# Last sample in two halves, first integer product on integers with a split input, and 33 unread products

**Profile.** How to read it: one execution, slowest core, us unless ns; L and a number is a source line. 1 busy time by engine, 2 the same in 40 slices (tenths; PEclk the granted TensorE clock), 3 DMA queues, 4 the chain that set the end, 5 groups by cost and what they waited for, 6 DMA issues and landing times.

```text
span 630.8 us, 8557 instructions
## 1 busy us (share of the span) xinstructions
PE 573.4 (91%) x2315; PEld 349.4 (55%) x2315; DVE 526.5 (83%) x1657; ACT 519.0 (82%) x1046; POOL 384.5 (61%) x461
## 2 busy tenths in 40 slices
PE   4689999999999999999999999999999977667984
PEld 2246656655655655556655566656555545345674
DVE  7886878778678678889889777769999999999994
ACT  3879899899899899998899996679999999942342
POOL 6434654743753753988735758777786947542466
PEclk9889999999999999999999999999999997798996
DMA  9200000010000010000000000000000000000003
GB/s 266 74 1 2 1 20 1 1 30 1 0 22 0 2 30 1 0 6 1 2 0 1 1 2 1 1 0 2 2 0 2 1 2 0 17 2 17 1 1 100
DMA packets 13103, 9.63 MB, mean 15 GB/s; under 512 B 960, under 2 KB 11648, under 8 KB 13056
## 3 DMA queue, kind: packets, MB, share of 16 engines
q1 hardware_dynamic: 13056, 9.09, 5.0%
HBM read 6.99 MB, written 2.10 MB: 14 GB/s over the span
## 4 chain that ended last, share of the span: by engine, by line
PE 59%; DVE 23%; ACT 7%; POOL 6%; issue 4%; DMA 1%; POOLq 0%; SPq 0%; DVEq 0%; ACTq 0%
PE bank L966 14%; PE bank L903 8%; PE bank L921 4%; PE bank L955 4%; PE bank L957 4%; PE bank L956 4%; PE bank L938 4%; PE bank L1062 3%; PE bank L931 3%; PE bank L926 3%; PE bank L1071 3%; PE bank L1041 2%; DVE res L1246 2%; DVE qx L1563 2%; DVE rT L1630 1%
## 5 line engine op out<-in xcount | busy, mean ns | idle before, releaser
L955 PE MATMUL bank<-x1h,w1h 128*128 128x512 f32 x128 | 85.0, 664 | 2.5 <-DVE x1l L1395 1.6
L333 POOL TENSOR_SCALAR ve<-mv 128x4 f32<-128x4 f32 x32 | 18.1, 564 | 100.7 <-DVE mv L1382 100.4
L966 PE MATMUL bank<-rT,iT 128*128 128x512 f32 x128 | 65.4, 593 | 0.0
L966 PE MATMUL bank<-hS,iT 128*128 128x512 f32 x128 | 65.4, 593 | 0.0
L1125 PE MATMUL bank<-wguT,xT 128*128 128x352 f32 x128 | 50.0, 528 | 11.4 <-ACT xT L811 7.3
L1362 DVE BATCH_NORM_STATS2 st<-bank 128x6 f32<-128x128 f32 x128 | 28.4, 284 | 31.6 <-PE bank L903 31.6
L574 ACT ACTIVATE hS<-bank,vb_sb 128x512 f32<-128x512 f32 x64 | 43.8, 687 | 13.0 <-PE bank L957 12.7
L957 PE MATMUL bank<-x1h,w1l 128*128 128x512 f32 x128 | 50.6, 396 | 0.0
L956 PE MATMUL bank<-x1l,w1h 128*128 128x512 f32 x128 | 50.3, 393 | 0.0
L574 ACT ACTIVATE rT<-bank,vb_sb 128x512 f32<-128x512 f32 x64 | 44.0, 688 | 4.9 <-PE bank L957 4.8
L1125 PEld LDWEIGHTS bank<-wguT,xT 128*128 128x128 f32 x128 | 26.0, 219 | 27.4 <-ACT xT L811 8.8
(11 more groups left out here) (256 smaller groups left out, 1808.4 us busy)
## 6 DMA issues: line engine op xcount, KB each, us to landing
res<-in_x SPq DMA_DIRECT2D x8, 256.0 KB, 4.7
iT<-in_w SPq DMA_DIRECT2D x8, 256.0 KB, 2.8
out_x<-res SPq DMA_DIRECT2D x8, 256.0 KB, 2.3
iT<-in_wa SPq DMA_DIRECT2D x4, 193.5 KB, 3.1
q_sb<-in_q SPq DMA_DIRECT2D x2, 256.0 KB, 5.1
s_sb<-in_s SPq DMA_DIRECT2D x2, 256.0 KB, 5.6
iT<-in_wo SPq DMA_DIRECT2D x4, 64.0 KB, 1.9
wgu_sb<-in_wgu SPq DMA_DIRECT2D x2, 128.0 KB, 5.2
```

The costliest lines, as they stand in the source:

```text
L955: pe.matmul(bank[c % 2][:], hi, x1h[n % 2][:], start=True, stop=False)
L966: mm = pe.matmul(bank[2][:], w2s[n // NB % 2][:, c * P:(c + 1) * P], hq4[c][:], start=(c == 0), stop=(c == K - 1))
```

**Starting point.**

- time, median of 3 runs: 631.24 us (630.68 to 632.88)
- the profiled execution's own time; its span: 632.63 us; 630.8 us
- TensorE busy, share of the span: 573.4 us, 91%
- VectorE busy: 526.5 us, 83%
- ScalarE busy: 519.0 us, 82%
- GpSimd busy: 384.5 us, 61%
- chain that ended last, by engine: PE 59%, DVE 23%, ACT 7%, POOL 6%, issue 4%

**Reference program.**

```python
x = x + _layernorm(_L0_attn_ref(_layernorm(x)))  # 4 layers: linear attention, then 128 -> 512 -> 128 with gelu
x = x + _layernorm(_L0_ffn_ref(_layernorm(x)))   # integer weights
x = x + _layernorm(_L1_attn_ref(_layernorm(x)))  # two gates, linear recurrence along the tokens
x = x + _layernorm(_L1_ffn_ref(_layernorm(x)))   # FP4 rounding of inputs and weights
...
# in _L0_ffn_ref: G = H = 128, so one scale for each of the 512 columns of w1
w1 = _dequant(fc1_q, fc1_scales, G)     # (q - 128) * scale
y = jax.nn.silu(hf @ w1 + fc1_bias)
w2 = _dequant(fc2_q, fc2_scales, G)
z = y @ w2 + fc2_bias
...
# in _L1_ffn_ref: blocks of 16 are rounded to a grid of 8 values, scaled by the block's peak
gate = fp4_linear(x, w_gate)            # 128 -> 352
y = fp4_linear(x, w_up)
return fp4_linear(jax.nn.silu(gate) * y, w_down)   # 352 -> 128
```

**Patch.**

1. The last sample's hidden rounding, transposes, copies, down product, squares, add and store are done in two halves of 256 tokens (`part`: number 7 is the first half, 8 the second).
2. `fc1` multiplies by the unscaled integers (q - 128) in float32r; its input is split in a high and a low float32r part, so it is two products; the scales go into `silu_y`'s activation. New calls: `split_h` (8, GpSimd) and `rest_h` (6 on VectorE, 2 on GpSimd). GpSimd's scaling of w1f and the load of the broadcast scales are gone.
3. `keep_busy` adds 33 fp32 products of 128 x 128 by 128 x 256, in ten places of TensorE's list, into a bank that the call behind it writes.
4. The lists of calls of all engines from step 17 to 21 on and the bank tables are written anew. On VectorE, whole-sample calls change thus: statistics (`stats_a`, `_1`, `_2`, `_3`) 3 more, `rest_h` 6 new, `scale_h` 1 more, `copy_z` 3 fewer, `copy_q` 2 fewer, `rescale_x` 1 fewer, `rescale_h` one half more.

```diff
+        def part(n):
+            return (n, 0, C) if n < NB - 1 else (NB - 1, (n - NB + 1) * 2, (n - NB + 1) * 2 + 2)
...
+            def split_h(n):
...
+                pool.tensor_copy(x1h[n % 2][:], hT[n % 2][:]).then_inc(s["hh_ready"], 1)
+            def rest_h(n, **by):
+                pool.wait_ge(s["hh_ready"], n + 1)
+                after(pool, by)
+                pool.tensor_tensor(x1l[n % 2][:], hT[n % 2][:], x1h[n % 2][:].bitcast(F32), ALU.subtract)\
+                    .then_inc(s["hl_ready"], 1)
...
-                act.activation(y[n % 2][:, k, :], bank[B_F[n][k]][:], ACT.Silu, bias=vec_sb[:, 2 + k:3 + k])\
+                act.activation(y[n % 2][:, k, :], bank[B_F[n][k]][:], ACT.Silu, bias=vec_sb[:, 2 + k:3 + k],
+                               scale=vec_sb[:, 8 + k:9 + k])\
                    .then_inc(s["silu_done"], 1)
...
+            def keep_busy(times, b, **by):
+                freed(by)
+                for _ in range(times):
+                    pe.matmul(bank[b][:, 0:2 * P], ident[:], w2f[:, 0:2, :].rearrange("p k d -> p (k d)"), start=True, stop=True)
...
-                pe.matmul(bank[B_F[n][k]][:], w1f[:, k * P:(k + 1) * P], hT[n % 2][:], start=True, stop=True)\
-                  .then_inc(s["h1_done"], 1)
+                w = w1f[:, k * P:(k + 1) * P]
+                pe.matmul(bank[B_F[n][k]][:], w, x1h[n % 2][:], start=True, stop=False)
+                pe.matmul(bank[B_F[n][k]][:], w, x1l[n % 2][:], start=False, stop=True).then_inc(s["h1_done"], 1)
...
             def down_o(n, **by):
...
-                for c in range(C):
+                m, a, b = part(n)
+                for c in range(a, b):
...
+            keep_busy(4, 6, xT_ready=5); gate_r(4, xT_ready=5); gate_i(4, zT_ready=6); turn_z(5, s_added=1)
+            turn_s(2, r_done=4); turn_h(7, r_done=5); keep_busy(4, 6, hT_ready=8); turn_q(0, hT_ready=8)
...
+            turn_hq(2, 2, sg_done=18); keep_busy(7, 3, hb_done=17); turn_s(6, hb_done=17)
...
+            gate_up(7, 3, hb_done=30); down_o(6, t_ready=21); turn_hq(7, 0, hb_done=32); turn_hq(7, 1, sg_done=32)
+            turn_hq(7, 2, t_ready=22); keep_busy(1, 3, t_ready=24); down_o(7, t_ready=24); turn_hq(8, 0, t_ready=23)
+            turn_hq(8, 1, hb_done=31); turn_hq(8, 2, t_ready=25); keep_busy(1, 1, t_ready=27); down_o(8, t_ready=27)
```

More of the change, by code:

```diff
@@ L39, with sandwich @@
 LAST = STEPS - NB
[L40 to L58, removed]
+B_A = (4, 6, 4, 5, 7, 5, 5, 3)
+B_H = (6, 4, 5, 7, 5, 7, 6, 6)
+B_F = ((0, 1, 5, 1), (0, 1, 2, 1), (2, 1, 7, 6), (7, 4, 1, 6), (1, 6, 5, 6), (5, 1, 4, 1), (3, 2, 7, 1), (2, 3, 7, 6))
+B_Z = (6, 6, 2, 7, 6, 5, 3, 6)
+B_Y = (6, 2, 2, 5, 6, 7, 2, 6)
+B_E = (7, 1, 5, 0, 6, 1, 0, 1)
+B_R = (7, 1, 2, 0, 6, 1, 2, 1)
+B_I = (1, 7, 5, 6, 5, 7, 0, 0)
+B_S = (7, 2, 0, 0, 6, 7, 3, 7)
+B_Q = (6, 4, 6, 7, 2, 7, 1, 4)
+B_G = ((6, 5, 4, 5), (4, 7, 0, 7), (6, 3, 0, 5), (1, 2, 0, 3), (5, 5, 1, 6), (7, 2, 7, 4), (1, 3, 6, 2), (4, 5, 7, 1))
+B_U = ((3, 1, 6, 3), (3, 2, 5, 4), (0, 5, 3, 2), (3, 5, 6, 1), (3, 2, 4, 2), (4, 6, 1, 2), (2, 4, 5, 1), (3, 1, 0, 3))
+B_T = ((4, 7, 4), (6, 1, 7), (4, 6, 5), (3, 2, 3), (3, 1, 1), (1, 5, 4), (2, 7, 2), (3, 1, 3), (1, 0, 1))
+B_O = (4, 7, 5, 2, 6, 4, 2, 3, 1)
+B_W = (2, 6, 5)
+B_V = 4
+def sandwich(nc, x, wa, wo, w1, w2, vb, wri, vecs, q1, q2, s2, wgu, wd, out):
     with ExitStack() as ctx:
@@ L212, in spread, with hidden, per_block @@
             return t[:, 0:blocks].unsqueeze(2).broadcast_to([P, blocks, QB])
+        def part(n):
+            return (n, 0, C) if n < NB - 1 else (NB - 1, (n - NB + 1) * 2, (n - NB + 1) * 2 + 2)
+        def hidden(t, n):
+            _, a, b = part(n)
+            return t[:, a * INNER:b * INNER]
+        def per_block(t, n):
+            _, a, b = part(n)
+            return t[:, a * HB:b * HB]
         def vec(n, col):
@@ L260, in _ @@
                 sp.dma_start(wos, wo[i]).then_inc(s["wo_in"], 16)
[L262 to L265, removed]
+            for n in range(NB + 1):
+                m, a, b = part(n)
+                sp.wait_ge(s["o_added"], n + 1)
+                sp.dma_start(out[m, a * P:b * P].rearrange("(c p) d -> p c d", p=P),
+                             tok(row(res, m))[:, a:b, :]).then_inc(s["out_sent"], 16)
+            sp.wait_ge(s["out_sent"], 16 * (NB + 1))
         @block.gpsimd
@@ L344, in weight @@
                 if k == 0:
-                    pool.wait_ge(s["ffn_in"], 64)
+                    pool.wait_ge(s["ffn_in"], 48)
                     ins = pool.tensor_scalar(w1f[:], q1_sb[:], -128.0, None, ALU.add)
                 elif k == 1:
-                    pool.wait_ge(s["w1f_step"], 1)
-                    ins = pool.tensor_tensor(w1f[:], w1f[:], s1_sb[:], ALU.mult)
+                    ins = pool.tensor_scalar(w2f[:], q2_sb[:], -128.0, None, ALU.add)
                 elif k == 2:
-                    ins = pool.tensor_scalar(w2f[:], q2_sb[:], -128.0, None, ALU.add)
-                elif k == 3:
-                    pool.wait_ge(s["w1f_step"], 3)
+                    pool.wait_ge(s["w1f_step"], 2)
                     ins = pool.tensor_tensor(w2f[:], w2f[:], s2_sb[:], ALU.mult)
@@ L433, in inv_o @@
                 pool.wait_ge(s["sqo_done"], n + 1)
-                rsqrt(veo[:, n, :], rso[:, n, :], *mean_sq(n, acco, mvo, summed), EPS).then_inc(s["rso_ready"], 1)
+                m, a, b = part(n)
+                src, scale = mean_sq(m, acco, mvo, summed)
+                step(pool.tensor_scalar(veo[:, m, a:b], src[:, a:b], scale, EPS, ALU.mult, ALU.add))
+                pool.tensor_tensor(rso[:, m, a:b], veo[:, m, a:b], nhalf[:, 0:b - a], ALU.pow).then_inc(s["rso_ready"], 1)
+            def split_h(n):
+                pool.wait_ge(s["hT_ready"], n + 1)
+                if n < 2:
+                    pool.wait_ge(s["h_done"], (STEPS - 1 + n) * K)
+                else:
+                    pool.wait_ge(s["h1_done"], (n - 1) * K)
+                pool.tensor_copy(x1h[n % 2][:], hT[n % 2][:]).then_inc(s["hh_ready"], 1)
[4 more added lines that the diff above has]
+                    .then_inc(s["hl_ready"], 1)
             def over(ap):
@@ new lines, in _ @@
+            round1(28); inv2(25); sum2(26); round1(29); inv2(26); sum2(27); sum1(30); inv_a(0, VAR); sum1(31)
+            inv1(30); inv2(27); inv_a(1, VAR); gain_h(0, SUM); center_h(0); sum2(28); round1(30); inv1(31)
+            inv_a(2, VAR); inv2(28); gain_h(1, VAR); sum2(29); round1(31); ratio_h(0, SUM); split_h(0); inv_a(3, SUM)
+            gain_h(2, VAR); sum2(30); inv2(29); split_h(1); ratio_h(1, VAR); ratio_h(2, VAR); inv_a(4, VAR)
+            gain_h(3, VAR); split_h(2); inv2(30); sum2(31); gain_h(4, SUM); ratio_h(3, VAR); inv_d(0, VAR)
@@ new lines, in _ @@
+            gain_h(7, SUM); center_h(7); center_x(1); rescale_x(0); inv_s(2, VAR); split_h(7); inv_d(5, SUM)
+            inv_3(2, SUM); inv_s(3, SUM); rescale_x(1); rest_h(7, hl_ready=7); inv_2(5, SUM); center_e(5)
+            inv_3(3, SUM); inv_s(4, SUM); rescale_x(2); inv_3(4, SUM); ratio_h(6, VAR); restore_res(0); rescale_h(0)
+            inv_d(6, SUM); rescale_x(3); ratio_h(7, SUM); inv_2(6, SUM); restore_res(4); inv_s(5, SUM); rescale_x(4)
+            restore_res(3); inv_d(7, SUM); restore_res(1); inv_2(7, SUM); inv_3(5, SUM); restore_res(2)
@@ L699, in scale_h @@
                 act.wait_ge(s["h_turned"], n + 1)
-                need(act, "h1_done", (n - 1) * K)
+                need(act, "hl_ready", n - 1)
                 after(act, by)
@@ L717, in copy_z @@
                 after(act, by)
-                act.wait_ge(s["w1f_step"], 5)
+                act.wait_ge(s["w1f_step"], 4)
                 act.activation(zT[n % 2][:], bank[B_Z[n]][:], ACT.Identity, bias=b2h[:], scale=0.5)\
@@ L822, in copy_h @@
             def copy_h(n, i, **by):
+                m, a, b = part(n)
+                o = slice(a * P, b * P)
                 act.wait_ge(s["t_turned"], n * 3 + i + 1)
-                need(act, "o_done", n - 1)
+                need(act, "o_done", m - 1)
                 if n < 2 and i == 0:
@@ L828, in copy_h @@
                 after(act, by)
-                act.activation(hqT[n % 2][i][0:JW[i], :], bank[B_T[n][i]][0:JW[i], :], ACT.Identity)\
+                act.activation(hqT[m % 2][i][0:JW[i], o], bank[B_T[n][i]][0:JW[i], o], ACT.Identity)\
                    .then_inc(s["t_ready"], 1)
@@ new lines, in _ @@
+            gelu_f(26); gelu_h(27, 3); exp_table(0); exp_k(30); relu_k(31); exp_k(31); scale2(25); log_z(30)
+            exp_z(30); log_z(31); exp_z(31); gelu_table(0); gelu_f(27); gelu_h(28, 0); gelu_a(30); gelu_b(30)
+            gelu_h(28, 1); gelu_a(31); scale2(26); gelu_b(31); gelu_h(28, 2); gelu_h(28, 3); gelu_h(29, 0)
+            square1(0); gelu_f(28); scale1(30); gelu_h(29, 1); gelu_h(29, 2); scale2(27); gelu_h(29, 3)
+            gelu_h(30, 0); gelu_f(29); scale_h(0); gelu_h(30, 1); scale1(31); square_a(3, sta_ready=3); gelu_h(30, 2)
@@ new lines, in _ @@
```

(125 more changed lines are left out.)

337 lines of the change are left out of this document (129 added, 208 removed).

**Forecast.** It took TensorE, with VectorE and ScalarE nearly full, as the bound from 420 to 500 us, then VectorE alone, then a bare tail. 631.2 - 5.5 + 0.6 - 1 = about 625.5 us, range 618.5 to 632.5 us.

**Outcome.** The edit cost 0.55% of the run time.

The changed kernel took 635.77 us (median of 20 runs, 631.64 to 638.19) against 630.98 us before (20 runs, 630.12 to 632.96): ratio 1.0055, 95% interval 1.0039 to 1.0071. It is slower. Measured again beside the experiments it took 633.67 us against 632.32 us (1.0037, 1.0018 to 1.0057).

What follows compares the result with a forecast made beforehand.

Steps and rivals of the forecast that it cites:

- mostly where it idles ... I count nothing for them: The 33 unread products, 14 us of TensorE, mostly in its idle time, were counted as nothing beyond the tail.
- the strongest way to the slower side: Extra VectorE work (5 us) in its full stretch plus 3 us of hold-ups by unread products: about 634 us; slower 0.18.
- The clock: The unread products may keep TensorE's clock up; in the tail's down product this was worth up to 0.8 us.
- The tail: Behind the last rescale, 14.9 us before, halves were to save about 5.5 us on transposes, copies, product, squares and add.
- The down product's term: Last sample's down product, 5.34 us in the tail: 2.7 us less by halving, up to 0.8 us more from the clock.
- VectorE's added work: Subtractions and statistics less copies: net some 5 us between 420 and 610 us; doubled small instructions 0.6 us more.
- VectorE alone sets the pace after 500 us: After 500 us VectorE, at about 97% busy, was taken as the only engine setting the pace.
- The integer product's 1 us: Two products at 0.24 us spacing replace one of 0.86 us: 12 us off TensorE, counted as 1 us of gain.
- cannot follow far: Between 420 and 610 us VectorE idles only 8 us and gets net 5 us more work, so TensorE's relief helps little.

**Why the prediction was wrong.**

It forecast 625.5 us (its terms add up to 625.3 us), and the kernel got slower, 635.8 us. Main cause: the 33 products that nobody reads. With them alone taken out the kernel took 629.2 us, 0.9954 of before; with them 633.7 us on the same chip, 1.0037 of before. They turn a gain of 0.46% into a loss.

- **The step that failed: "mostly where it idles ... I count nothing for them".** TensorE did idle in those places, but its queue is in order and each block stands behind the wait for its bank. The products start when the idle time ends, just ahead of the transposes or products for which TensorE had been waiting. Four of them, 3.78 us, put the first quantized sample's transposes from 476.3 to 479.4 us; ScalarE waited 4.49 us for those, VectorE 2.24 us for ScalarE. Seven of them took 4.98 us behind a wait of 4.44 us and put the transposes behind them off by 3.7 us. With only these two blocks left out the kernel took 0.9968 of before, with only these two left in 1.0028: they are 4.4 us of the 5.2 us that all of them cost by the ratios (each ratio is uncertain by some 0.2%, 1.2 us). As the strongest way to the slower side the prediction named such a hold-up, 3 us in all, joined with more work for VectorE, at 634 us; that side came about, with a hold-up of 5.2 us.
- **The clock was no help.** From 560 to 580 us the granted clock was 1.00 and 0.93 in two profiles with the products and 0.82 without, yet VectorE, which sets the pace there, was busy for 17.71 and 17.23 us with them and 19.76 us without. With only the two blocks left out it was busy for 19.76 us too, at a clock of 1.00: the blocks made the hole, and the clock made no difference to VectorE there. Nor did the tail need them: without them the last down product took 1.59 us, with them 1.35 us behind 0.70 us of unread products. The two blocks ran partly at the lower of TensorE's two clock levels (1.2 and 2.4 GHz) themselves: 8 matmul records of the same shape took 1.99 us in one place, at a granted clock of 1.00, and 3.78 us in another, at 0.50; ahead of the slow one TensorE had idled for 1.96 us and 0.91 us with four transposes between. The Trainium skill, in "TensorE: Matmul & The Clock Gate", section "Why this matters for your kernels", advises against idle gaps between bursts of matmuls. The trace agrees that the clock falls after such gaps (without the products, eight transposes behind 5.61 us of idling took 2.05 us instead of 1.05 us); that filling them pays is what this case contradicts, where another engine sets the pace and the fill runs after the gap.
- **The tail was right, within a microsecond.** Forecast 5.5 us shorter behind the last rescale; measured 14.93 to 8.55 us, 6.4 us. The down product's term was too small: 2.7 us and up to 0.8 us for the clock were forecast, and it fell from 5.34 to 1.35 us. Left out was that the new order takes the adds of two earlier samples, 2.2 us of VectorE's work, out of the tail, where VectorE had idle time, and puts them ahead of the last rescale, where it is full.
- **VectorE's added work was right in size.** About 5 us net and 0.6 us for the doubled small instructions were forecast; its busy time rose by 4.2 us, from 526.5 to 530.7 us (by 5.2 us without the unread products). That VectorE alone sets the pace after 500 us was read too early: from 500 to 540 us ScalarE was busy for 19.40 and 18.75 of 20 us as well.
- **The integer product's 1 us is not refuted.** The prediction held that VectorE "cannot follow far" and counted 1 us for 12 us off TensorE. The 12 us are sound: in the changed kernel the float32r products follow each other at 0.23 to 0.24 us, where one fp32 product took 0.86 us. With that product in fp32 and unsplit again the kernel took 1.0124 of before instead of 1.0037, 5.5 us more: VectorE was busy for 14.03 of 20 us from 420 to 440 us, against 18.95 us with the split product. But this is its price in an order of calls made for the split; the kernel before, with the fp32 product in its own order, had VectorE busy for 17.62 us there. The traces of the kernel before and of the changed kernel without the unread products show what VectorE made of the relief: up to its last rescale it idles 5.5 us less and has 7.4 us more to do, 2.2 us of which are the adds taken from the tail. So relief and new order together freed about half of the 12 us for VectorE, and its added work used that up.
- **What stays open.** Undoing one part at a time gives prices that do not add up: tail (6.4 us won), integer product (5.5 us won) and unread products (5.2 us lost) would make the kernel 6.7 us faster, not 2.3 to 4.8 us slower. Each part was undone within an order of calls made for the changed kernel, and that can overstate what it is worth in the old one: undoing the halves cost 11 us, of which 4.4 us came from ScalarE's order. The account by profiles does close: without the unread products 7.4 us more work for VectorE, 5.5 us less idle time and a tail 6.8 us shorter make the span 4.9 us shorter, near the 5.9 us of the forecast's terms; all runs of that kernel, by the ratio, make it 2.9 us. The price of the new order was not run by itself. Nor is it shown why the changed kernel's runs spread over 6.6 us and those before over 2.8 us; without the two blocks 12 runs still spread over 5.5 us.

**What to carry to other kernels.**

Fill an engine's idle time only with work that can run during the wait: a product put behind the semaphore that ends the idle time, into the bank that it frees, is paid for by whatever comes next (here with 3.2 us of delay for 3.8 us of products, and 3.7 us for 5.0 us). Ask which engine sets the pace before paying for TensorE's clock; and look through the in-order queues behind a delayed hand-over, since the copy that waits for it holds up unrelated work too. When a part is undone to price it, read in the trace how much of the difference is the order that had been fitted to it.

**What the runs showed of the hardware.**

- A block of fill products did not bring the clock back at once: the seven products took 4.98 and 5.47 us in two profiles of the changed kernel and 6.14 us in that of the kernel with two blocks alone, and ScalarE's wait behind them grew with them (3.21, 3.71, 4.38 us). In the first of these the granted clock was 0.50 from 557.5 to 559.0 us, amid the block, and 1.00 from 560.9 to 564.0 us, behind it. The Trainium skill, in "TensorE: Matmul & The Clock Gate", section "Part 1: The HAM clock gate", says that the point where the clock comes back varies from run to run; the two profiles of the changed kernel agree.
- VectorE was slow beside GpSimd in some pairs of instructions. With the last sample whole, two VectorE passes over 128 x 1408 took 2.39 and 2.35 us instead of 1.62 us; GpSimd was busy from 620.74 to 624.15 us, during the first and the first 0.9 us of the second. In the kernel before, a VectorE instruction that takes 0.42 us elsewhere took 2.81 us at 547.32 us while GpSimd rescaled 128 x 1408 (546.91 us, 2.94 us). That GpSimd held VectorE up was read from the overlap and not tested. The Trainium skill, in "SBUF — State Buffer", section "SBUF: two separate sides", says that the two share a pair of SBUF ports, which for some VectorE instructions the one that starts first holds to its end; the second case agrees, for VectorE's instruction ended at 550.13 us, 0.28 us after GpSimd's:

```profile
546.91 2.94 POOL L491 TENSOR_TENSOR rT<-qx,scl 128x1408 f32<-128x1408 f32 x1
547.32 2.81 DVE L1577 TENSOR_SCALAR q_sb<-r 128x512 int32<-128x512 int32 x1
```
